# A re-planned transformer layer: new slot tables for five engines, two scan banks and two pv banks instead of three and one, and plainer loads

## The chip, the cores and the metric

The kernel runs on one core of a Trainium2 chip. The metric is device time in microseconds, the median of three runs. TensorE does matrix products into PSUM banks, ScalarE functions of one tensor (exponential, GELU, copies with a bias), VectorE reductions and operations on two tensors, GpSimd further elementwise work, and SyncE issues most of the DMAs in the order of its program. Each engine runs its own program in order; they wait for each other by semaphores.

## The reference

For each of 16 batch items, x is 256 x 256 (tokens by channels), the context is 256 x 256 too, and there are 16 heads of 16 channels:

```python
x_norm = modulate(_ln(x), shift_a, scale_a)
q, k, v = split(x_norm @ W_qkv + b_qkv)              # "x": self attention
x = x + gate_a[:, None] * (softmax(q k^T * scale) v @ W_proj + b_proj)
q_c = _ln(x) @ W_qc + b_qc                            # "y": cross attention
k_c, v_c = split(_ln(context) @ W_kvc + b_kvc)
x = x + softmax(q_c k_c^T * scale) v_c @ W_cproj + b_cproj
x_norm2 = modulate(_ln(x), shift_m, scale_m)
h = gelu(x_norm2 @ W_mlp1 + b_mlp1) @ W_mlp2 + b_mlp2
return x + gate_m[:, None] * h
```

The shifts, scales and gates are six slices of `silu(cond) @ W_mod + b_mod`.

## The kernel before, in words

The batch items go through a software pipeline. Step t (from -1 to 18) has two sections, A and B, of 16 slots each. Every slot of A handles one head pair position: a *scan* of the self attention of item t (scores of one head in [query, key] layout, line 641, from which VectorE takes the maximum of each row, `MX`, line 928) and a *score* of the cross attention of item t-2 (scores in the other layout, line 651, of which ScalarE takes the exponential into `P`, line 782). In B the scan is that of the cross attention of item t-1 and the score that of the self attention of item t. Scan and score matmuls use different halves of TensorE's rows and are issued alternately. The scan of a head runs a section ahead of its score, because the maximum must be known first: `max_x0`, `max_x1`, `max_y0`, `max_y1` turn eight heads' maxima by TensorE, ScalarE copies them to `MT`, and a DMA of SyncE puts them into one row of the stacked queries `QS`, so that the score matmul subtracts them (49 rows: 3 x 16 channels and one for the maximum).

Float32 operands are split into a high and a low part for TensorE's `f32r` kind. A projection (`q_x`, `k_x`, `q_y`, `k_y`; lines 545, 727, 844) goes to a PSUM bank, ScalarE writes its high part to `SQ` or `SK` (semaphore `s_hi`), VectorE the low part (`s_lo`), and SyncE stacks three copies for each of two row halves into `QS` and `KS`: six DMAs in `stack` (line 309), and for `q_y`, whose `QS_y` has one buffer, twice six in `half_stack` (line 323), for the heads of slots 0 to 7 (`q_y0`) and 8 to 15 (`q_y1`). The first slot of A on TensorE waits for `k_x` and `q_x`, the first of B for `k_y` and `q_y0`, slot 8 of B for `q_y1`; slots 0 and 8 of any section wait also for the maxima's row (`s_row`).

All other work is placed by hand-readable tables, one for each engine: an entry `("T_y", -1, 8)` under "A" means that, after slot 8 of section A, the engine issues task T_y for item t-1. `run` issues slot s, then the entries of slot s in the table's order. SyncE and GpSimd have no slots of their own, so for them only the order of the entries counts. The tasks on TensorE: `T_*` transposes of normed inputs (526), `up*` and `down*` the MLP (545, 584), `v_*` the values (555), `out_*` the output projections (575), `pv_*` the products of `P` and `V` for four heads (597). ScalarE alternates between exponential and GELU, and each change of function costs a table load, which stands in the trace under the line of the operation that follows. On VectorE, `pt`, `pn`, `po` turn and scale a half's attention output (852 to 872), `out_*` and `down*` add (880 to 896), `stats_*` are statistics (818), `norm_y` (829). GpSimd does roots (`root_y`), `norm_x`, `norm_c`, `norm_m`, the split of `T_x` and `T_m`, gates and sums. All four tables refer to the same chain for item t-1 in A: out_x, stats_y, root_y, norm_y, T_y, q_y, its loads, and the scan in the next B.

PSUM has eight banks: `NSCAN` for scans (TensorE waits before scan n for the reduction of scan n - NSCAN), two for scores (before score n for the exponential of n - 2), `NPV` for pv halves, and `NBANK` = 2, shared by all other results in the order of TensorE's table: each user waits until the user before the last one was read (`take`, `emptied`).

Of the kernel before, what the change touches and what calls it, by code (L numbers as in the profile page):

```python
# [19 lines left out]
NSCAN, NPV, NBANK = 3, 1, 2  # L20
# [6 lines left out]
    "A": [("max_y1", -2, 1), ("gate_a", 0, 5), ("gate_m", -3, 5), ("k_x", 1, 9), ("max_x0", 0, 12), ("q_y0", -1, 13),  # L27
          ("q_y1", -1, 13), ("x_in", 2, 14), ("q_x", 1, 15)],
    "B": [("max_x1", 0, 0), ("max_y0", -1, 1), ("out", -3, 4), ("k_y", 0, 6), ("c_in", 1, 14)],
}  # L30
PE_PLAN = {
    "A": [("up0a", -3, 0), ("up0b", -3, 0), ("up1a", -3, 0), ("up1b", -3, 0), ("pv_x3", -1, 0), ("max_y1", -2, 2),
          ("v_xa", 0, 2), ("v_xb", 0, 2), ("T_x", 1, 4), ("up2a", -3, 4), ("up2b", -3, 5), ("out_xa", -1, 5),
          ("out_xb", -1, 5), ("k_xa", 1, 7), ("k_xb", 1, 7), ("up3a", -3, 7), ("up3b", -3, 7), ("pv_y0", -2, 8),
          ("T_y", -1, 8), ("max_x0", 0, 8), ("pv_y1", -2, 9), ("q_ya", -1, 10), ("q_yb", -1, 10), ("q_xa", 1, 15),
          ("q_xb", 1, 15), ("pv_y2", -2, 15)],
    "B": [("pv_y3", -2, 0), ("max_x1", 0, 0), ("v_ya", -1, 1), ("down0a", -3, 3), ("v_yb", -1, 3), ("down0b", -3, 3),
          ("T_c", 0, 4), ("out_ya", -2, 4), ("out_yb", -2, 5), ("pv_x0", 0, 7), ("k_ya", 0, 7), ("k_yb", 0, 7),
          ("max_y0", -1, 9), ("pv_x1", 0, 9), ("T_m", -2, 12), ("down1a", -3, 12), ("down1b", -3, 12),
          ("pv_x2", 0, 14)],  # L40
}
ACT_PLAN = {
    "A": [("up0", -3, 0), ("up1", -3, 0), ("max_y1", -2, 1), ("v_x", 0, 2), ("T_x", 1, 4), ("up2", -3, 5),
          ("k_x", 1, 7), ("up3", -3, 7), ("T_y", -1, 8), ("max_x0", 0, 9), ("q_y", -1, 10), ("q_x", 1, 15)],
    "B": [("max_x1", 0, 0), ("v_y", -1, 3), ("T_c", 0, 4), ("k_y", 0, 7), ("max_y0", -1, 10), ("T_m", -2, 12)],
}
DVE_PLAN = {
    "A": [("pt_x1", -1, 0), ("pn_x1", -1, 1), ("po_x1", -1, 2), ("stats_c", 0, 4), ("out_x", -1, 5),
          ("stats_y", -1, 7), ("k_x", 1, 7), ("norm_y", -1, 7), ("T_y", -1, 8), ("pt_y0", -2, 10), ("q_y", -1, 11),
# [53 lines left out]
def build(nc, x, ctx_in, cond, bias, rows_in, bv_rows, wm1, wm2, wqk, wvx, wqc, wkvc, wo, wup, wdown, out):  # L103
# [8 lines left out]
    with es:  # L112
# [169 lines left out]
        def _(sp):  # L282
# [763 lines left out]
```

## Time and profile before

| | us |
|---|---|
| median of 3 runs | 996.11 (995.19 to 997.83) |
| the profiled execution | 997.83 |
| its span | 996.0 |
| TensorE busy in it | 897.4 |
| VectorE | 626.5 |
| ScalarE | 591.3 |
| GpSimd | 348.3 |

The span is the time from the first to the last instruction in the profile. Busy is the time in which at least one instruction of the engine ran; matmul ends are modelled, since matmuls are pipelined. The mean granted clock of TensorE over the span is 0.93 of full speed.

### The profile page before, as it was taken

How to read it: one execution, taken by the hardware profiler on the slowest of the kernel's cores; microseconds unless marked ns; L12 is line 12 of the kernel's file. 1: busy time of each engine (PE TensorE's matmuls, PEld its weight loads, DVE VectorE, ACT ScalarE, POOL GpSimd, SP SyncE). 2: the span in 40 equal slices, each digit the busy share in tenths (PEclk: the TensorE clock that was granted, in tenths of full speed). 3: DMA queues.
4: the chain of work that ended last, by engine and by line, in shares of the span. 5: the costliest groups of instructions: out<-in, count | busy, mean ns of one | idle time of the engine just before them, and what ended most of it. 6: DMA issues, size and time to landing. Idle time of an engine off the chain costs nothing.

```text
span 996.0 us, 19309 instructions
## 1 busy us (share of the span) xinstructions
PE 897.4 (90%) x7216; PEld 669.8 (67%) x7216; DVE 626.5 (63%) x1302; ACT 591.3 (59%) x1058; POOL 348.3 (35%) x398
## 2 busy tenths in 40 slices
PE   5487889899999999999989999999999898898777
PEld 5355566677677767676767767777767576665656
DVE  2537587767677677677676767767767667543320
ACT  2142557758495848576675849584857648372342
POOL 4604044334352605252433425250525332130312
PEclk9768699999999999999999999999999899797889
DMA  6664455435363543544343536344453413030001
GB/s 202 151 95 78 81 94 92 86 66 101 62 108 75 97 86 75 108 75 92 59 92 70 100 63 108 75 94 89 76 108 75 80 28 68 30 55 33 22 1 32
DMA packets 77311, 79.21 MB, mean 80 GB/s; under 512 B 9729, under 2 KB 71810, under 8 KB 76834
## 3 DMA queue, kind: packets, MB, share of 16 engines
q1 hardware_dynamic: 76930, 77.43, 40.9%
q8 instruction: 58, 0.95, 0.5%
q10 hardware_dynamic: 288, 0.54, 0.2%
q14 instruction: 35, 0.29, 0.1%
HBM read 22.82 MB, written 4.26 MB: 27 GB/s over the span
## 4 chain that ended last, share of the span: by engine, by line
PE 58%; ACT 22%; DVE 8%; issue 6%; POOL 2%; DMA 2%; SPq 1%; POOLq 0%; DVEq 0%; ACTq 0%
PE bank L545 14%; PE bank L584 11%; PE pv L597 9%; PE scan L641 9%; ACT P L782 6%; ACT L782 4%; PE score L651 4%; PE bank L575 3%; PE bank L555 3%; ACT L735 3%; ACT HH L735 3%; PE bank L526 3%; DVE MX_x L928 2%; ACT xm L709 2%; DVE SQ_y L844 1%
## 5 line engine op out<-in xcount | busy, mean ns | idle before, releaser
L782 ACT ACTIVATE P<-score 128x512 f32<-128x512 f32 x512 | 287.3, 595 | 161.1 <-PE score L651 154.8
L928 DVE TENSOR_REDUCE MX_y<-scan 128x2 fp32r<-128x512 f32 x256 | 168.0, 679 | 76.3 <-PE scan L641 76.2
L928 DVE TENSOR_REDUCE MX_x<-scan 128x2 fp32r<-128x512 f32 x256 | 166.4, 678 | 14.4 <-PE scan L641 14.3
L545 PE MATMUL bank<-xT_y,W 128*128 128x256 f32 x960 | 138.2, 296 | 4.5 <-DVE xT_y L836 3.8
L401 POOL TENSOR_TENSOR var_eps_m<-mv_m,eps 128x2 f32<-128x2 f32 x16 | 3.1, 194 | 371.4 <-DVE mv_m L822 371.4
L545 PEld LDWEIGHTS bank<-xT_y,W 128*128 128x128 f32 x960 | 124.1, 197 | 12.6 <-DVE xT_y L836 6.1
L641 PE MATMUL scan<-KS_y,QS_y 48*128 48x256 f32 x512 | 114.9, 330 | 17.2 <-issue 14.4
L584 PE MATMUL bank<-w_down,HH 128*128 128x256 f32 x512 | 126.8, 399 | 1.0 <-ACT HH L735 1.0
L651 PE MATMUL score<-QS_y,KS_y 49*128 49x256 f32 x512 | 111.0, 321 | 15.8 <-ACT P L782 15.8
L641 PEld LDWEIGHTS scan<-KS_y,QS_y 48*128 48x128 f32 x512 | 75.7, 196 | 70.7 <-issue 54.1
L641 PE MATMUL scan<-KS_x,QS_x 48*128 48x256 f32 x512 | 109.7, 324 | 14.7 <-DMA QS_x<-SQ_x 9.5
L651 PE MATMUL score<-QS_x,KS_x 49*128 49x256 f32 x512 | 112.8, 330 | 4.9 <-ACT P L782 3.9
L584 PEld LDWEIGHTS bank<-w_down,HH 128*128 128x128 f32 x512 | 98.9, 200 | 16.8 <-issue 1.5
L641 PEld LDWEIGHTS scan<-KS_x,QS_x 48*128 48x128 f32 x512 | 73.3, 192 | 49.9 <-issue 23.4
L651 PEld LDWEIGHTS score<-QS_y,KS_y 49*128 49x128 f32 x512 | 72.4, 189 | 25.9 <-ACT P L782 22.1
L651 PEld LDWEIGHTS score<-QS_x,KS_x 49*128 49x128 f32 x512 | 75.0, 198 | 11.6 <-ACT P L782 9.9
L597 PE MATMUL pv<-P,V_y 128*32 128x256 f32 x1024 | 77.5, 427 | 0.0
L896 DVE TENSOR_TENSOR y<-bank,gate_m 128x256 f32<-128x256 f32 x32 | 13.6, 424 | 100.4 <-PE bank L584 100.4
L597 PE MATMUL pv<-P,V_x 128*32 128x256 f32 x1024 | 71.1, 397 | 0.9 <-ACT P L782 0.9
L545 PE MATMUL bank<-xT_x,W 128*128 128x256 f32 x384 | 65.4, 331 | 5.9 <-POOL xT_x L430 5.9
L852 DVE STREAM_TRANSPOSE PT<-pv 128x512 f32<-128x512 f32 x64 | 45.3, 708 | 35.4 <-PE pv L597 35.4
L545 PEld LDWEIGHTS bank<-xT_x,W 128*128 128x128 f32 x384 | 58.2, 229 | 10.7 <-issue 3.9
(109 smaller groups left out, 1410.7 us busy)
## 6 DMA issues: line engine op xcount, KB each, us to landing
KS_x<-SK SPq DMA_DIRECT2D x96, 128.0 KB, 4.3
QS_x<-SQ_x SPq DMA_DIRECT2D x96, 128.0 KB, 4.7
KS_y<-SK SPq DMA_DIRECT2D x96, 128.0 KB, 4.3
QS_y<-SQ_y SPq DMA_DIRECT2D x192, 64.0 KB, 2.6
x_in<-in_x SPq DMA_DIRECT2D x16, 256.0 KB, 3.7
c_in<-in_ctx SPq DMA_DIRECT2D x16, 256.0 KB, 5.1
gate_a<-d_gate SPq DMA_DIRECT2D x16, 256.0 KB, 3.6
gate_m<-d_gate SPq DMA_DIRECT2D x16, 256.0 KB, 3.7
```

Of the source, the lines that this page charges most:

```text
L526: last = nc.tensor.transpose(to[:, c * N + a * 128:c * N + (a + 1) * 128], xn[k][:, a, c * 128:(c + 1) * 128], ident[:, :])
L545: last = nc.tensor.matmul(to[:, i * N:(i + 1) * N], w[p][:, c, (blk + i) * 128:(blk + i + 1) * 128], xT[k][:, q, c, :], start=(n == 0), st ...
L555: last = nc.tensor.matmul(to[:, a * H:(a + 1) * H], xT[k][:, p, c, a * 128:(a + 1) * 128], w[q][:, c, c0:c0 + H], start=(n == 0), stop=(n ...
L575: last = nc.tensor.matmul(to[:, a * H:(a + 1) * H], OT[:, half, a * 128:(a + 1) * 128], w[:, half, :], start=(half == 0), stop=(half == 1))
L584: last = nc.tensor.matmul(to[:, 0:H], HH[:, c, a * 128:(a + 1) * 128], w_down[:, c, :], start=(c == 0), stop=(c == FB - 1))
L597: last = nc.tensor.matmul(pv_bank[half % NPV][32 * j:32 * j + 32, g * N:(g + 1) * N], V[s][:, kb, head_of(half, g, j), :], P[:, (4 * grp + ...
L641: scanned = nc.tensor.matmul(scan_bank[n % NSCAN][:, i * N:(i + 1) * N], QS[s1][b1 % 2][row:row + 3 * HD, p, i * 128:(i + 1) * 128], KS[s1 ...
L651: scored = nc.tensor.matmul(score_bank[s % 2][:, i * N:(i + 1) * N], KS[s2][b2 % 2][row:row + 3 * HD + 1, p, i * 128:(i + 1) * 128], QS[s2 ...
L735: last = nc.scalar.activation(HH[:, 2 * u + i, :], src[:, i * N:(i + 1) * N], ACT.Gelu_apprx_tanh, bias=bias_cols[:, col:col + 1])
L782: nc.scalar.activation(P[:, s % 8, :, :].rearrange("p a n -> p (a n)"), score_bank[s % 2][:, :], ACT.Exp, scale=SCALE).then_inc(s_exp, 1)
L852: nc.vector.transpose(PT[:, :, :, :].rearrange("p a b c -> p (a b c)"), pv_bank[half % NPV][:, :])\
L928: nc.vector.tensor_reduce(MX[s1][:, half, :, par, p], scan_bank[n % NSCAN][:, :].rearrange("p (a n) -> p a n", a=NB), AXIS.X, ALU.max, neg ...
```

## The change

The tables of all five engines are written anew. The number of scan banks goes from three to two, that of pv banks from one to two. In `stack` and `half_stack` SyncE waits for the low part (`s_lo`) before the first DMA, where before it waited for the high part, issued the DMAs of the high part and then waited for the low one; the order of the six DMAs is by row half first. `maxima` issues two DMAs of four rows each, one for each row half, instead of one DMA with a strided target; the waits on `s_row` count 32 instead of 16.

```diff
@@ -17,45 +17,44 @@
 EPS = 1e-6
 SCALE = HD ** -0.5
 HI, LO = 0, 1
-NSCAN, NPV, NBANK = 3, 1, 2
+NSCAN, NPV, NBANK = 2, 2, 2
 FIRST, LAST = -1, B + 2
 
 
 
 
 SP_PLAN = {
-    "A": [("max_y1", -2, 1), ("gate_a", 0, 5), ("gate_m", -3, 5), ("k_x", 1, 9), ("max_x0", 0, 12), ("q_y0", -1, 13),
-          ("q_y1", -1, 13), ("x_in", 2, 14), ("q_x", 1, 15)],
-    "B": [("max_x1", 0, 0), ("max_y0", -1, 1), ("out", -3, 4), ("k_y", 0, 6), ("c_in", 1, 14)],
+    "A": [("gate_a", 0, 3), ("max_y1", -2, 3), ("gate_m", -3, 4), ("x_in", 2, 7), ("k_x", 1, 11), ("max_x0", 0, 12),
+          ("q_y0", -1, 12), ("q_y1", -1, 13), ("q_x", 1, 15)],
+    "B": [("c_in", 1, 0), ("max_x1", 0, 0), ("max_y0", -1, 1), ("k_y", 0, 4), ("out", -3, 15)],
 }
 PE_PLAN = {
-    "A": [("up0a", -3, 0), ("up0b", -3, 0), ("up1a", -3, 0), ("up1b", -3, 0), ("pv_x3", -1, 0), ("max_y1", -2, 2),
-          ("v_xa", 0, 2), ("v_xb", 0, 2), ("T_x", 1, 4), ("up2a", -3, 4), ("up2b", -3, 5), ("out_xa", -1, 5),
-          ("out_xb", -1, 5), ("k_xa", 1, 7), ("k_xb", 1, 7), ("up3a", -3, 7), ("up3b", -3, 7), ("pv_y0", -2, 8),
-          ("T_y", -1, 8), ("max_x0", 0, 8), ("pv_y1", -2, 9), ("q_ya", -1, 10), ("q_yb", -1, 10), ("q_xa", 1, 15),
-          ("q_xb", 1, 15), ("pv_y2", -2, 15)],
-    "B": [("pv_y3", -2, 0), ("max_x1", 0, 0), ("v_ya", -1, 1), ("down0a", -3, 3), ("v_yb", -1, 3), ("down0b", -3, 3),
-          ("T_c", 0, 4), ("out_ya", -2, 4), ("out_yb", -2, 5), ("pv_x0", 0, 7), ("k_ya", 0, 7), ("k_yb", 0, 7),
-          ("max_y0", -1, 9), ("pv_x1", 0, 9), ("T_m", -2, 12), ("down1a", -3, 12), ("down1b", -3, 12),
-          ("pv_x2", 0, 14)],
+    "A": [("up0a", -3, 0), ("up1a", -3, 0), ("up0b", -3, 0), ("up1b", -3, 0), ("pv_x3", -1, 1), ("max_y1", -2, 1),
+          ("v_xa", 0, 2), ("v_xb", 0, 2), ("T_x", 1, 2), ("up2a", -3, 3), ("up2b", -3, 5), ("out_xa", -1, 5),
+          ("out_xb", -1, 5), ("k_xa", 1, 7), ("k_xb", 1, 7), ("up3a", -3, 7), ("pv_y0", -2, 7), ("up3b", -3, 7),
+          ("T_y", -1, 8), ("max_x0", 0, 9), ("pv_y1", -2, 9), ("q_ya", -1, 10), ("q_yb", -1, 10), ("q_xa", 1, 11),
+          ("q_xb", 1, 12), ("pv_y2", -2, 15)],
+    "B": [("pv_y3", -2, 1), ("max_x1", 0, 1), ("v_ya", -1, 1), ("v_yb", -1, 1), ("down0a", -3, 2), ("down0b", -3, 4),
+          ("out_ya", -2, 4), ("out_yb", -2, 4), ("T_c", 0, 5), ("pv_x0", 0, 6), ("k_ya", 0, 7), ("k_yb", 0, 7),
+          ("max_y0", -1, 9), ("pv_x1", 0, 9), ("T_m", -2, 11), ("down1a", -3, 11), ("down1b", -3, 13),
+          ("pv_x2", 0, 15)],
 }
 ACT_PLAN = {
-    "A": [("up0", -3, 0), ("up1", -3, 0), ("max_y1", -2, 1), ("v_x", 0, 2), ("T_x", 1, 4), ("up2", -3, 5),
-          ("k_x", 1, 7), ("up3", -3, 7), ("T_y", -1, 8), ("max_x0", 0, 9), ("q_y", -1, 10), ("q_x", 1, 15)],
-    "B": [("max_x1", 0, 0), ("v_y", -1, 3), ("T_c", 0, 4), ("k_y", 0, 7), ("max_y0", -1, 10), ("T_m", -2, 12)],
+    "A": [("up0", -3, 0), ("up1", -3, 0), ("max_y1", -2, 1), ("v_x", 0, 2), ("T_x", 1, 2), ("up2", -3, 5),
+          ("k_x", 1, 6), ("up3", -3, 7), ("T_y", -1, 7), ("q_y", -1, 10), ("max_x0", 0, 10), ("q_x", 1, 11)],
+    "B": [("max_x1", 0, 0), ("v_y", -1, 0), ("T_c", 0, 5), ("k_y", 0, 7), ("max_y0", -1, 8), ("T_m", -2, 11)],
 }
 DVE_PLAN = {
-    "A": [("pt_x1", -1, 0), ("pn_x1", -1, 1), ("po_x1", -1, 2), ("stats_c", 0, 4), ("out_x", -1, 5),
-          ("stats_y", -1, 7), ("k_x", 1, 7), ("norm_y", -1, 7), ("T_y", -1, 8), ("pt_y0", -2, 10), ("q_y", -1, 11),
-          ("pn_y0", -2, 12), ("q_x", 1, 15), ("po_y0", -2, 15)],
-    "B": [("pt_y1", -2, 2), ("pn_y1", -2, 2), ("po_y1", -2, 2), ("down0", -3, 3), ("T_c", 0, 5), ("out_y", -2, 5),
-          ("stats_m", -2, 5), ("k_y", 0, 8), ("pt_x0", 0, 9), ("down1", -3, 11), ("pn_x0", 0, 13),
-          ("stats_x", 2, 15), ("po_x0", 0, 15)],
+    "A": [("pt_x1", -1, 0), ("stats_c", 0, 2), ("pn_x1", -1, 3), ("po_x1", -1, 3), ("out_x", -1, 5),
+          ("stats_y", -1, 6), ("k_x", 1, 7), ("norm_y", -1, 7), ("T_y", -1, 8), ("pt_y0", -2, 10), ("q_y", -1, 11),
+          ("q_x", 1, 13), ("pn_y0", -2, 14), ("po_y0", -2, 15)],
+    "B": [("pt_y1", -2, 0), ("pn_y1", -2, 0), ("po_y1", -2, 0), ("down0", -3, 3), ("out_y", -2, 4), ("T_c", 0, 5),
+          ("stats_m", -2, 5), ("k_y", 0, 9), ("pt_x0", 0, 10), ("down1", -3, 13), ("pn_x0", 0, 14), ("po_x0", 0, 14),
+          ("stats_x", 2, 14)],
 }
 POOL_PLAN = {
-    "A": [("gate", -1, 11), ("norm_x", 1, 11), ("T_x", 1, 11), ("x_bias", 0, 14), ("root_y", -1, 14),
-          ("x2_bias", -3, 15)],
-    "B": [("norm_c", 0, 5), ("norm_m", -2, 7), ("x1_bias", -1, 12), ("sum0", -3, 14), ("T_m", -2, 14),
+    "A": [("norm_x", 1, 0), ("gate", -1, 2), ("T_x", 1, 3), ("root_y", -1, 7), ("x_bias", 0, 9), ("x2_bias", -3, 10)],
+    "B": [("norm_c", 0, 0), ("norm_m", -2, 9), ("T_m", -2, 9), ("sum0", -3, 15), ("x1_bias", -1, 15),
           ("sum1", -3, 15)],
 }
 BANKED = {"up0", "up1", "up2", "up3", "max_x0", "max_x1", "max_y0", "max_y1", "out_x", "out_y", "T_c", "T_y", "T_x",
@@ -297,28 +296,23 @@
             def stack(which, s, b):
 
                 src, dst, parts = {"q": (SQ[s], QS[s][b % 2], (HI, HI, LO)), "k": (SK, KS[s][b % 2], (HI, LO, HI))}[which]
-                sp.wait_ge(s_hi[f"{which}_{s}"], b + 1)
+                sp.wait_ge(s_lo[f"{which}_{s}"], b + 1)
                 if b >= 2:
                     sp.wait_ge(s_score_full, SCORES[s, b - 2] + NH)
-                for part in (HI, LO):
-                    if part == LO:
-                        sp.wait_ge(s_lo[f"{which}_{s}"], b + 1)
-                    for c in (c for c in range(3) if parts[c] == part):
-                        for par in range(2):
-                            row = 64 * par + HD * c
-                            sp.dma_start(dst[row:row + HD, :, :].bitcast(fp32),
-                                         src[:, part, par, :].bitcast(fp32)).then_inc(s_load[f"{which}_{s}"], 16)
+                for par in range(2):
+                    for c, part in enumerate(parts):
+                        row = 64 * par + HD * c
+                        sp.dma_start(dst[row:row + HD, :, :].bitcast(fp32),
+                                     src[:, part, par, :].bitcast(fp32)).then_inc(s_load[f"{which}_{s}"], 16)
 
             def half_stack(half, b):
 
                 if half == 0:
-                    sp.wait_ge(s_hi["q_y"], b + 1)
+                    sp.wait_ge(s_lo["q_y"], b + 1)
                 if b >= 1:
                     sp.wait_ge(s_score_full, SCORES["y", b - 1] + PAIRS * (half + 1))
-                for c, part in enumerate((HI, HI, LO)):
-                    if half == 0 and part == LO:
-                        sp.wait_ge(s_lo["q_y"], b + 1)
-                    for par in range(2):
+                for par in range(2):
+                    for c, part in enumerate((HI, HI, LO)):
                         row = 64 * par + HD * c
                         sp.dma_start(QS["y"][b % 2][row:row + HD, 4 * half:4 * half + 4, :].bitcast(fp32),
                                      SQ["y"][64 * half:64 * half + 64, part, par, :].bitcast(fp32))\
@@ -326,8 +320,10 @@
 
             def maxima(s, half, b):
                 sp.wait_ge(s_MT[s][half], b + 1)
-                sp.dma_start(QS[s][b % 2][3 * HD:3 * HD + 65:64, 4 * half:4 * half + 4, :].bitcast(fp32),
-                             MT[half][:, :].bitcast(fp32)).then_inc(s_row[s][half], 16)
+                for par in range(2):
+                    row = 64 * par + 3 * HD
+                    sp.dma_start(QS[s][b % 2][row:row + 1, 4 * half:4 * half + 4, :].bitcast(fp32),
+                                 MT[half][4 * par:4 * par + 4, :].bitcast(fp32)).then_inc(s_row[s][half], 16)
 
             def load_gate_a(b):
                 if b > 0:
@@ -632,7 +628,7 @@
                     if scans is not None and s1 == "y" and s % PAIRS == 0:
                         pe.wait_ge(s_load[f"q_y{s // PAIRS}"], LOADS * (b1 + 1))
                     if scores is not None and s % PAIRS == 0:
-                        pe.wait_ge(s_row[s2][s // PAIRS], 16 * (b2 + 1))
+                        pe.wait_ge(s_row[s2][s // PAIRS], 32 * (b2 + 1))
                     for i in range(NB):
                         if scans is not None:
                             n, row = scans + s, 64 * (1 - par)
@@ -748,9 +744,9 @@
 
             def maxima(s, half, b):
                 if s == "x":
-                    wait(act, s_row["y"][half], 16 * (b - 1))
+                    wait(act, s_row["y"][half], 32 * (b - 1))
                 else:
-                    act.wait_ge(s_row["x"][half], 16 * min(b + 2, B))
+                    act.wait_ge(s_row["x"][half], 32 * min(b + 2, B))
                 src = full(act, f"max_{s}{half}", b)
                 nc.scalar.activation(MT[half][:, :], src[0:PAIRS, 0:N], ACT.Copy).then_inc(s_MT[s][half], 1)
```

## Rows read from the trace of the kernel before

**Rows 1.** The page's busy shares, and its slices: tenths busy

```profile
PE 897.4 (90%) x7216; PEld 669.8 (67%) x7216; DVE 626.5 (63%) x1302; ACT 591.3 (59%) x1058; POOL 348.3 (35%) x398
...
PE   5487889899999999999989999999999898898777
```

**Rows 2.** Timeline of VectorE: start, length, line, operation, tiles, idle before it

```profile
457.17 0.69 DVE L836 TENSOR_TENSOR xT_y<-bank,xT_y 128x512 fp32r<-128x512 f32 x1 [1.60 <-ACT xT_y L699]
...
511.26 0.69 DVE L836 TENSOR_TENSOR xT_y<-bank,xT_y 128x512 fp32r<-128x512 f32 x1 [1.61 <-ACT xT_y L699]
```

**Rows 3.** Windows: length, busy us by engine, mean clock, DMA share, GB/s

```profile
491.00:521.00 30.00, 27.00 (x254) 21.22 (x252) 23.78 (x52) 25.02 (x44) 13.00 (x15) 1.00 0.57 105
521.00:545.40 24.40, 24.25 (x206) 17.50 (x207) 15.31 (x31) 11.85 (x23) 8.64 (x10) 1.00 0.31 58
...
437.30:491.40 54.10, 52.23 (x454) 39.02 (x452) 38.68 (x81) 36.82 (x66) 21.18 (x25) 0.97 0.48 84
```

**Rows 4.** Chain of waits, 503 to 546: start, length, what

```profile
512.10 1.67 PE bank L545 x12
...
519.56 1.28 issue
...
538.18 0.60 ACT P L782
```

**Rows 5.** Timeline of SyncE's queue, and the page's DMA row of QS_y

```profile
506.63 3.81 SPq L309 DMA_DIRECT2D KS_x<-SK  x6
511.90 0.55 SPq L329 DMA_DIRECT2D QS_x<-MT  x1
514.74 8.30 SPq L323 DMA_DIRECT2D QS_y<-SQ_y  x12
...
QS_y<-SQ_y SPq DMA_DIRECT2D x192, 64.0 KB, 2.6
```

**Rows 6.** Timeline of TensorE: pv, two slots in a row, one slot and pv, three slots

```profile
464.88 1.94 PE L597 MATMUL pv<-P,V_y 128*32 128x256 f32 x16
...
503.23 0.38 PE L641 MATMUL scan<-KS_x,QS_x 48*128 48x256 f32 x1
...
503.90 0.86 PE L545 MATMUL bank<-xT_x,W 128*128 128x256 f32 x5
...
506.96 0.38 PE L641 MATMUL scan<-KS_x,QS_x 48*128 48x256 f32 x1
...
507.39 1.07 PE L597 MATMUL pv<-P,V_y 128*32 128x256 f32 x16
...
537.61 0.38 PE L641 MATMUL scan<-KS_y,QS_y 48*128 48x256 f32 x1
...
539.25 0.66 PE L526 MATMUL bank<-ident,xn_y 128*128 128x128 f32 x4
```

**Rows 7.** Timeline of ScalarE

```profile
508.78 1.28 ACT L782 ACT_TABLE_LOAD   x1
510.07 0.60 ACT L782 ACTIVATE P<-score 128x512 f32<-128x512 f32 x1
510.56 0.59 ACT L699 ACTIVATE xT_y<-bank 128x512 fp32r<-128x512 f32 x1
...
511.52 0.36 ACT L755 ACTIVATE MT<-bank 8x256 fp32r<-8x256 f32 x1
...
514.61 2.97 ACT L782 ACTIVATE P<-score 128x512 f32<-128x512 f32 x5
```

**Rows 8.** Timeline of VectorE, reductions, SK, xn_y, SQ_y

```profile
504.05 1.28 DVE L928 TENSOR_REDUCE MX_x<-scan 128x2 fp32r<-128x512 f32 x2
...
506.71 0.88 DVE L844 SCALAR_TENSOR_TENSOR SK<-bank,bias_cols,SK 128x256 fp32r<-128x256 f32 x2 [0.44 <-ACT SK L727]
507.50 1.54 DVE L829 TENSOR_SCALAR xn_y<-x,mv_y,rstd_y 128x256 f32<-128x256 f32 x2
...
514.84 0.86 DVE L844 SCALAR_TENSOR_TENSOR SQ_y<-bank,bias_cols,SQ_y 128x256 fp32r<-128x256 f32 x2
```

## The prediction

> **What bounds the kernel now.** I read the page's busy shares and slices first. TensorE is busy 897.4 of 996.0 us, and in the slices of the steady part its digit is 9 everywhere [rows 1]; no other engine passes 63%. So TensorE looks like the bound, but it is not quite. One period of the pipeline (an A section and a B section) is 54.1 us: VectorE's write of the low part of xT_y comes at 457.17 and again at 511.26 [rows 2]. The windows split that period [rows 3]: in A (491 to 521) TensorE is busy 27.00 of 30.00 us, in B (521 to 545.4) 24.25 of 24.40. About 3 us of each A is idle, B has almost none. A third view, the chain of waits, says what ends A [rows 4]: ScalarE's copy of xT_y, VectorE's xT_y, TensorE's q_y (512.10), later 1.28 us of "issue" (519.56) that end with a scan at 520.84, the first slot of B. The profile names no engine for that gap, but the queue does: the section's first slot waits for the loads of q_y0. SyncE issues 12 loads of QS_y from 514.74 [rows 5]; at the pace of the six of KS_x (3.81 us, 0.635 each [rows 5]) the first six, which are q_y0, are issued by 518.5; the slot starts 2.4 us later, which fits the 2.6 us to landing [rows 5]. So the loop is: start of A, out_x, statistics and xn_y, T_y, q_y, its loads, start of B; and from there TensorE alone until the next A.
>
> **The plans, section A.** I hold the start of this A where it is in the trace, let the new order run from there, and compare the times on that loop.
>
> *Up to xn_y.* The same TensorE tasks stand ahead of out_x, but the slots among them are cut apart: a single slot takes 0.43 us (506.96 to 507.39), two in a row 0.67 (503.23 to 503.90) [rows 6]. Before, slots 15 and 0, 1 and 2, 3 and 4 ran as pairs; after, only 4 and 5 (6 and 7 stay a pair). That is one more group and a somewhat later start, +0.3 on out_x. ScalarE is nearly full here (25.02 of A's 30.00 us [rows 3]); up to the last GELU, which ends at 508.78 when a table load begins [rows 7], the new order has the same work, so I take no gain. stats_y goes ahead of one reduction (0.64, half of the 1.28 at 504.05 [rows 8]), but xn_y does not follow it: xn_y at 507.50 starts when SK ends (506.71 + 0.88) [rows 8], and SK waits for TensorE. k_x is one exponential earlier on ScalarE, worth 0.1 at most. GpSimd's root_y, now ahead of x_bias, gives nothing for the same reason. Sum: xn_y ends at 509.25 instead of 509.04, +0.2.
>
> *T_y and slot 10.* The T_y copy moves ahead of the exponential of slot 8 and so ahead of the table load (1.28 us) that the exponential needs. It starts when the four transposes end (xn_y at 509.25, then 0.66 as in [rows 6], and 0.1 for the signals), at 510.0 instead of 510.56 [rows 7], a gain of 0.6. The load then starts at 510.55 and not at 508.78, and the exponential of slot 8 ends at 512.45, where it ended at 510.67. TensorE has slot 9, max_x0 and pv_y1 meanwhile (to 511.55), then slot 10, which needs the score bank of slot 8: it starts at 512.5, q_y at 512.9. Before, q_y started at 512.10 [rows 4]. Net +0.8. This is the term with least certainty, since a gain and a loss meet in it: the bounds are -0.6 (slot 10 held by nothing) and +1.3 (the whole load uncovered).
>
> *The queue.* Before, the first load went out when ScalarE had written q_y's high part, 2.6 us after TensorE began q_y (514.74 [rows 5] for 512.10 [rows 4]), and the four high ones covered VectorE's low part, 0.86 us at 514.84 [rows 8]. Now the high part is written at 515.5, and all six wait for the low one: +0.95 with the semaphore. Yet a second thing takes its place. ScalarE's max_x0 now stands behind q_y, so MT is written at about 515.8 (before at 511.52 [rows 7], when the queue was free), and SyncE has max_x0 ahead of q_y0, now as two DMAs. One takes 0.55 [rows 5], so the pair holds the queue until 517.05, and q_y0's low part has long been there. The six loads end at 520.85, land at 523.2: slot 0 of B comes at 523.2, not 520.84. From the end of q_y on this is +1.55, whereof 0.95 would be lost by the new wait alone. Bounds: 0.95 (the maxima's transfer not in the way) and 2.2 (each issue also 0.1 longer).
>
> The new q_x tasks between slots 11 and 12 fill time in which TensorE waited for exponentials (five in 2.97 us from 514.61 [rows 7]); but q_xa itself waits for MT's bank, and slots 14 and 15 for exponentials behind SQ_x. TensorE reaches the end of pv_y2 at about 521.4, inside the wait for the loads. No gain, no loss. A: +0.8 + 1.55 = +2.35.
>
> **Section B.** It is TensorE-bound, so what counts is its idle. There is one place: three slots in a row (537.61 to 539.25, 1.64 us for 0.43 + 2 x 0.24 = 0.91 of work) where the third waits for the exponential at 538.18 [rows 4, 6]. After, the slots run in pairs with T_m, down1a and down1b between them. Gain 0.74. The number of groups is the same (ten). x_in, c_in and out change places on SyncE: out goes last, behind k_y, which frees k_y; gate_a comes first and waits for the gate; all of these had microseconds of slack. T_m on GpSimd comes ahead of x1_bias and sum0: also off the loop. max_x1 goes behind twelve loads of q_y, six of q_x and c_in: from 517.05 on 18 x 0.635 + 0.6 + 1.2 = 13.2 us and 2.6 of landing, so it is there at 532.9; B's slot 10 was at 537.6 [rows 6], slot 8 stands 2 us ahead of it, and B starts 2.4 later, so it is needed at 538.
>
> **Banks.** With two scan banks a slot needs the reduction two slots before, not three. In the new order each long stretch of VectorE (xn_y 1.54, SK 0.88, xT_y behind 1.61 of waiting [rows 8, 2]) stands where TensorE has other tasks before the next but one slot. I find no slot late by more than 0.1, and take 0; the ends are -0 and +0.7 a period, a reduction's length (half of 1.28 [rows 8]). The second pv bank removes a wait that the trace of before doesn't show: 0.
>
> **Sum.** +2.35 - 0.74 = +1.6 us a period. There are 16 q_y, hence 15 periods: +24 us. A term for the clock comes on top. In the windows one period has a mean clock of 0.97, the next 1.00 [rows 3]; the difference, 0.03 of 54.1, is 1.6 us of TensorE's full speed lost, and the pv group at 464.88 shows it at the lower of the two levels, 1.2 GHz: 1.94 us instead of 1.07 [rows 6]. Both periods last 54.1 us, so the wait for q_y0's loads hid the loss. After, the idle ahead of B is longer; if the low clock reaches into B, nothing hides it. Bounds 0 and 1.6 a period, I take 0.15, since most of a low stretch would still lie where A waits: +2 in all. The fill and drain of the pipeline I take as unchanged. The profiled execution took 997.83 us for its span of 996.0; the median of the runs is 996.11. From the median: 996 + 24 + 2 = 1022.
>
> The rows show a table load of 1.28 us at 508.78 and the next activation at 510.07, so 0.01 between them [rows 7]. The Trainium skill (ScalarE: Activation LUTs, "What ACT_TABLE_LOAD costs") adds a drain of about 1.38 us to each load of about 1.28. By that rule the exponential behind the T_y copy would come 1.38 later still, and the sum would be about 1043. The trace here contradicts it.
>
> **Rivals.** *The new wait isn't felt to its full size:* if MT is ready before q_y's copy, or slot 10 isn't late, only 0.95 of the queue's term stays, against 0.74 won in B: +0.2 a period, 999. For it: the loop has two places with bounds of both signs. Against: the order on ScalarE is fixed, max_x0 behind q_y. *Faster:* the earlier T_y copy (0.6) and stats_y (0.6) and B's 0.74 are all collected, and only the wait for the low part is paid: -1.0 a period, 981. It decides where TensorE gets to q_y at 511.1, before the exponential of slot 8; the program order, slot 10 ahead of q_y, speaks against it. *The clock:* each period has a stretch at the low level in B: +1.6 more, 15 x 3.2 = 48, 1044. For it: the idle ahead of B grows by more than half a microsecond and B has no slack. *Two scan banks:* VectorE's reductions become late in both sections, +0.7 more a period, 1033.
>
> **Chances.** Forecast 0.55 (its own range 1012 to 1031), little felt 0.12, faster 0.07, clock 0.14, banks 0.12. The range that holds 8 of 10: 1004 to 1042. What can be told from no change is about 0.3%, 3 us. Faster by more 0.07, within 0.05, slower 0.88.
>
> **What would show it.** In the trace after: a period of 55.5 to 56.5 us between two writes of xT_y; six q_y0 loads issued right behind two MT transfers, about 2.3 us after the end of q_y on TensorE; a gap of 1.5 us or more ahead of B's slot 0; the exponential of slot 8 behind the T_y copy and a load; no idle at slots 10 to 12 of B. The forecast is wrong if B's slot 0 doesn't wait for the loads, if q_y on TensorE comes as early as before, or if B grows.

## The result and the profile after

The changed kernel takes 1062.62 us (median of 4 runs, 1058.76 to 1063.86), the kernel before 995.65 in the same session: ratio 1.066, 95% interval 1.063 to 1.070. The forecast was slower, 1022 (1004 to 1042). The sign was right, the size was not: 67 us instead of 26, outside the range.

The page's busy shares and slices of the kernel after (as in [rows 1]):

```profile
PE 931.7 (88%) x7216; PEld 678.6 (64%) x7216; DVE 641.7 (61%) x1302; ACT 590.2 (56%) x1058; POOL 349.7 (33%) x398
...
PE   5587889899898989899998989898999989797877
...
PEclk9567688999898989999899989899998999898888
```

TensorE does the same 7216 matmuls and is "busy" 34 us longer, in a span 63 us longer. A digit of 8 in the steady part marks a slice with waits in it, and the granted clock, the last line, falls to 8 in one slice out of three or four. The changed kernel is four lines shorter from the loads on, so its L832 is L836 of the kernel before. One period, as the VectorE timeline answers [rows 2]:

```profile
554.56 0.69 DVE L832 TENSOR_TENSOR xT_y<-bank,xT_y 128x512 fp32r<-128x512 f32 x1 [0.91 <-PE bank L560]
...
613.47 0.69 DVE L832 TENSOR_TENSOR xT_y<-bank,xT_y 128x512 fp32r<-128x512 f32 x1 [0.91 <-PE bank L560]
```

58.9 us, against 54.1. The windows of two periods, A from 593.2 and from 651.5, B from 626.0 and from 684.4 (columns as in [rows 3]):

```profile
593.20:626.00 32.80, 29.00 (x248) 21.44 (x245) 23.32 (x49) 24.66 (x42) 13.33 (x15) 0.96 0.36 75
626.00:651.50 25.50, 25.50 (x204) 18.36 (x204) 16.05 (x32) 11.89 (x24) 7.71 (x9) 0.92 0.47 82
651.50:684.40 32.90, 29.51 (x252) 21.71 (x244) 23.55 (x49) 24.94 (x43) 13.45 (x16) 0.95 0.36 74
684.40:710.10 25.70, 25.56 (x206) 18.23 (x206) 16.23 (x32) 12.12 (x24) 7.82 (x9) 0.93 0.54 84
```

Both parts are longer. A is 32.8 instead of 29.5 us. B is 25.5 to 25.7 instead of 24.5, although TensorE has next to no idle in it: its mean clock is 0.92 to 0.93 where it was 1.00 [rows 3], and 0.08 of 25.5 us is 2.0 us of full speed lost.

Where A's time goes is read from three timelines of the period that starts at 593.2: ScalarE and VectorE around T_y (answering [rows 7] and [rows 8]), GpSimd beside them, and SyncE's queue (answering [rows 5]).

```profile
608.95 0.60 ACT L778 ACTIVATE P<-score 128x512 f32<-128x512 f32 x1
609.57 1.28 ACT L731 ACT_TABLE_LOAD   x1
610.86 0.84 ACT L731 ACTIVATE HH<-bank,bias_cols 128x256 f32<-128x256 f32 x2
612.77 0.60 ACT L695 ACTIVATE xT_y<-bank 128x512 fp32r<-128x512 f32 x1 [1.06 <-PE bank L522]
613.38 1.28 ACT L778 ACT_TABLE_LOAD   x1
614.68 1.78 ACT L778 ACTIVATE P<-score 128x512 f32<-128x512 f32 x3
617.57 0.84 ACT L723 ACTIVATE SQ_y<-bank,bias_cols 128x256 fp32r<-128x256 f32 x2 [1.11 <-PE bank L541]
618.30 0.36 ACT L751 ACTIVATE MT<-bank 8x256 fp32r<-8x256 f32 x1
...
609.96 2.00 DVE L825 TENSOR_SCALAR xn_y<-x,mv_y,rstd_y 128x256 f32<-128x256 f32 x2
...
618.52 0.87 DVE L840 SCALAR_TENSOR_TENSOR SQ_y<-bank,bias_cols,SQ_y 128x256 fp32r<-128x256 f32 x2
...
609.24 1.28 POOL L441 TENSOR_TENSOR x_bias<-x_in,gate_a 128x512 f32<-128x512 f32 x1
610.49 1.31 POOL L458 TENSOR_TENSOR x_bias<-x,gate_m 128x512 f32<-128x512 f32 x1
...
618.68 1.32 SPq L325 DMA_DIRECT2D QS_x<-MT  x2
620.11 7.64 SPq L317 DMA_DIRECT2D QS_y<-SQ_y  x12
```

Three things stand here. ScalarE waits 1.06 us for the transposes of T_y, copies, and only then loads the table (613.38) for the exponential of slot 8, which so ends at 615.28. VectorE's xn_y takes 2.00 us, where it took 1.54, beside two GpSimd instructions in a row. And the two maxima DMAs hold the queue until 620.0, 0.6 us past the low part of q_y, which VectorE has written by 619.4. TensorE shows the same places as its idle:

```profile
612.02 0.66 PE L522 MATMUL bank<-ident,xn_y 128*128 128x128 f32 x4 [0.84 <-DVE xn_y L825]
...
615.33 0.38 PE L647 MATMUL score<-QS_y,KS_y 49*128 49x256 f32 x1 [0.60 <-ACT P L778]
...
615.76 1.70 PE L541 MATMUL bank<-xT_y,W 128*128 128x256 f32 x12
...
618.71 0.97 PE L541 MATMUL bank<-xT_x,W 128*128 128x256 f32 x6 [0.82 <-ACT MT L751]
...
622.49 0.38 PE L647 MATMUL score<-QS_y,KS_y 49*128 49x256 f32 x1 [0.92 <-ACT P L778]
...
623.45 1.93 PE L593 MATMUL pv<-P,V_y 128*32 128x256 f32 x16
...
626.00 0.55 PE L637 MATMUL scan<-KS_y,QS_y 48*128 48x256 f32 x1 [0.62 <-issue]
627.16 1.93 PE L593 MATMUL pv<-P,V_y 128*32 128x256 f32 x16
```

Two pv groups take 1.93 us instead of 1.07, as in [rows 6] at the lower level. The first, at 623.45, is still in A; the last line is inside B. The clock's own record has the low level from 623.30 to 630.13.

To compare all kernels I worked out, from the traces, the means over nine middle periods (columns: the loop's four steps in A, from slot 0 to VectorE's xT_y, from there to ScalarE's SQ_y, to the first q_y0 load, to slot 0 of B; then the lengths of A and B, and the time at the low clock in B; all in us a period). They are of the one profiled execution of each kernel, which need not be the median one: it took 1039.3 us with pv twice, for a median of 1044.9.

| kernel | median us | to xT_y | to SQ_y | to load | to B | A | B | low in B |
|---|---|---|---|---|---|---|---|---|
| before | 995.7 | 19.86 | 2.62 | 0.86 | 6.20 | 29.54 | 24.50 | 0.07 |
| after | 1062.6 | 20.28 | 4.09 | 2.54 | 5.97 | 32.88 | 25.85 | 4.38 |
| tables alone | 1034.4 | 20.29 | 4.10 | 1.77 | 5.92 | 32.08 | 25.05 | 2.58 |
| all but the tables | 1059.8 | 20.03 | 2.62 | 1.85 | 6.60 | 31.10 | 27.32 | 1.34 |
| before, 2+2 banks | 1044.0 | 20.03 | 2.62 | 0.86 | 7.02 | 30.54 | 26.77 | 0.08 |
| after, 3+1 banks | 1059.7 | 20.29 | 4.10 | 2.54 | 5.93 | 32.86 | 25.59 | 3.80 |
| after, early loads | 1056.9 | 20.29 | 4.10 | 2.54 | 6.07 | 33.00 | 25.77 | 4.20 |
| after, one maxima DMA | 1043.3 | 20.28 | 4.10 | 1.85 | 5.90 | 32.14 | 25.34 | 3.23 |
| after, both of these | 1036.5 | 20.29 | 4.10 | 1.77 | 5.87 | 32.02 | 24.70 | 1.80 |
| after, max_x0 first | 1054.7 | 20.29 | 4.10 | 1.85 | 5.94 | 32.18 | 25.77 | 4.19 |
| after, pv twice | 1044.9 | 20.29 | 4.10 | 2.54 | 6.22 | 33.15 | 23.94 | 0.07 |
| tables, old GpSimd order | 1021.1 | 19.39 | 4.10 | 1.77 | 5.87 | 31.12 | 24.07 | 0.38 |
| before, new B lists | 982.7 | 19.99 | 2.62 | 0.87 | 6.23 | 29.70 | 24.12 | 0.47 |

### The profile page after: what moved, and what is told of

Same layout as the page of the kernel before. It is cut to its first block, busy times and chain, and to the rows that moved or that the text cites. A ratio compares the mean times of both kernels' runs of the same rounds, so it can differ in the third digit from the quotient of the medians.

```text
span 1059.2 us, 19372 instructions
## 1 busy us (share of the span) xinstructions
PE 931.7 (88%) x7216; PEld 678.6 (64%) x7216; DVE 641.7 (61%) x1302; ACT 590.2 (56%) x1058; POOL 349.7 (33%) x398
## 4 chain that ended last, share of the span: by engine, by line
PE 73%; ACT 8%; DVE 7%; issue 6%; DMA 2%; SPq 1%; POOL 1%; ACTq 0%; POOLq 0%; DVEq 0%
PE bank L541 17%; PE scan L637 12%; PE pv L593 11%; PE bank L580 10%; PE score L647 6%; PE bank L551 6%; PE bank L571 5%; PE bank L522 4%; DVE xn_y L825 3%; ACT P L778 2%; ACT L778 2%; PE bank L560 2%; ACT SK L723 1%; DVE SK L840 1%; SPq L305 1%
## 5 line engine op out<-in xcount | busy, mean ns | idle before, releaser
L924 DVE TENSOR_REDUCE MX_x<-scan 128x2 fp32r<-128x512 f32 x256 | 171.3, 681 | 71.8 <-PE scan L637 71.8
L647 PE MATMUL score<-QS_y,KS_y 49*128 49x256 f32 x512 | 122.2, 334 | 26.1 <-ACT P L778 25.9
L637 PE MATMUL scan<-KS_x,QS_x 48*128 48x256 f32 x512 | 127.7, 349 | 18.3 <-DMA QS_x<-SQ_x 9.8
L541 PE MATMUL bank<-xT_y,W 128*128 128x256 f32 x960 | 141.0, 295 | 0.5 <-ACT HH L731 0.5
L637 PEld LDWEIGHTS scan<-KS_x,QS_x 48*128 48x128 f32 x512 | 79.4, 200 | 63.0 <-issue 36.5
L580 PEld LDWEIGHTS bank<-w_down,HH 128*128 128x128 f32 x512 | 95.5, 196 | 18.6 <-ACT HH L731 1.2
L593 PE MATMUL pv<-P,V_y 128*32 128x256 f32 x1024 | 88.3, 475 | 0.0
L647 PEld LDWEIGHTS score<-QS_x,KS_x 49*128 49x128 f32 x512 | 78.0, 206 | 7.1 <-ACT P L778 4.7
L541 PEld LDWEIGHTS bank<-xT_x,W 128*128 128x128 f32 x384 | 53.2, 207 | 22.2 <-ACT MT L751 14.1
L731 ACT ACTIVATE HH<-bank,bias_cols 128x256 f32<-128x256 f32 x128 | 51.9, 471 | 14.0 <-PE bank L541 13.7
```

The lines of the kernel that those rows point to most:

```text
L541: last = nc.tensor.matmul(to[:, i * N:(i + 1) * N], w[p][:, c, (blk + i) * 128:(blk + i + 1) * 128], xT[k][:, q, c, :], start=(n == 0), st ...
L580: last = nc.tensor.matmul(to[:, 0:H], HH[:, c, a * 128:(a + 1) * 128], w_down[:, c, :], start=(c == 0), stop=(c == FB - 1))
L593: last = nc.tensor.matmul(pv_bank[half % NPV][32 * j:32 * j + 32, g * N:(g + 1) * N], V[s][:, kb, head_of(half, g, j), :], P[:, (4 * grp + ...
L637: scanned = nc.tensor.matmul(scan_bank[n % NSCAN][:, i * N:(i + 1) * N], QS[s1][b1 % 2][row:row + 3 * HD, p, i * 128:(i + 1) * 128], KS[s1 ...
L647: scored = nc.tensor.matmul(score_bank[s % 2][:, i * N:(i + 1) * N], KS[s2][b2 % 2][row:row + 3 * HD + 1, p, i * 128:(i + 1) * 128], QS[s2 ...
L731: last = nc.scalar.activation(HH[:, 2 * u + i, :], src[:, i * N:(i + 1) * N], ACT.Gelu_apprx_tanh, bias=bias_cols[:, col:col + 1])
```

## The experiments

Medians of separate sessions differ by a few us for the kernel before (991.8 to 996.4), so a difference is held against its own session's ratio.

### The tables, and everything but the tables

`b_plans` is the kernel before with all five new tables; `b_rest` is the kernel before with the other edits, of the banks, of `stack`, `half_stack` and `maxima`, and of the waits on `s_row`:

```diff
-NSCAN, NPV, NBANK = 3, 1, 2
+NSCAN, NPV, NBANK = 2, 2, 2
...
```

> The kernel before with the five new tables alone: three scan banks, one pv bank, the loads that start on the high part and the single maxima DMA stay. Theory one (the tables carry the loss, by a longer loop in A and by the low clock in B behind it): about 1035 to 1050, some two thirds or more of the 67 us between 995.7 and 1062.6, with a period near 57.5. Rival (banks, waits and the second maxima DMA carry it, and the tables alone would be near neutral): 990 to 1010, a period near 54.

> The kernel before with everything of the change but the tables: two scan banks, two pv banks, all loads behind the low part, two maxima DMAs. Theory one: the wait for the low part delays the first slot of B by 0.95 us a period, and the second maxima DMA costs nothing since it is issued before q_y is ready: 1010 to 1018. Rival (two scan banks hurt in an order that was made for three): 1035 or more, with waits of scans for reductions grown from 36 us in total.

1034.4 (ratio 1.045, 1.036 to 1.054) and 1059.8 (1.070, 1.062 to 1.078). The first fell just below the theory's range and far from the rival's. The second missed it: 1010 to 1018 was expected, and the rival holds. Held against the kernel before of their session (992.3), the parts cost 42 and 67 us, and both together cost 67, so they are no sum. In `b_rest` the first load leaves 1.85 us behind SQ_y instead of 0.86: 0.99 a period, which is the forecast's 0.95 for the wait for the low part, and some 15 us. The rest is told by the banks alone.

### The banks, in either order

`b_banks` is the kernel before with the first edit above only; `a_banks` is the changed kernel with that line undone.

> The kernel before with two scan banks and two pv banks and nothing else of the change. Theory (in the old tables a scan runs into reductions that stand behind VectorE's wait for xT_y, as TensorE's 65 us of waiting for reductions in the run of everything but the tables shows, against 6 in the kernel before): most of that run's loss, 1035 to 1050. Rival (it was the wait for the low part): 1000 to 1012.

> The changed kernel with three scan banks and one pv bank. Theory one: scans that wait for reductions are not on the loop: 1056 to 1063. Rival (the two scan banks hold TensorE up): a gain of half a microsecond or more a period, 1052 or less.

1044.0 (1.050, 1.045 to 1.056) and 1059.7 (1.071, 1.063 to 1.078). The banks of the change cost 48 us in the old tables and nothing that can be told in the new ones. The edit also gives pv a second bank; the waits below are for scans. The waits (who for whom, us in total, times, longest) of the kernel before with two scan banks:

```profile
PE scan L641 <- DVE MX_x L928: 34.5, 50, 3.2
PE scan L641 <- DVE MX_y L928: 31.9, 59, 2.2
```

66 us of TensorE's matmuls waiting for reductions, against 5.9 in the kernel before and 12.8 in the changed one (the 36 of the expectation for `b_rest` counts weight loads too). A grows by 1.0 us a period and B by 2.3 (26.77 for 24.50). Taken slot by slot, some 26 of the 66 us lie at slots 13 to 15 of A and some 22 at slots 11, 12 and 14 of B. There the old tables have slots in a row with nothing between them: 11 to 15 in A, 10 to 12 and 13 to 14 in B. In the new tables the longest such run is three, slots 13 to 15 of A, where the changed kernel waits 1.7 us. So the tables and the banks belong together, and the bank edit explains none of the loss of the whole.

### The queue ahead of q_y0

`a_loads` restores `stack` and `half_stack` in the changed kernel, `a_max1` the single DMA of `maxima`, `a_lm` both:

```diff
-                for par in range(2):
-                    row = 64 * par + 3 * HD
-                    sp.dma_start(QS[s][b % 2][row:row + 1, 4 * half:4 * half + 4, :].bitcast(fp32),
-                                 MT[half][4 * par:4 * par + 4, :].bitcast(fp32)).then_inc(s_row[s][half], 16)
+                sp.dma_start(QS[s][b % 2][3 * HD:3 * HD + 65:64, 4 * half:4 * half + 4, :].bitcast(fp32),
+                             MT[half][:, :].bitcast(fp32)).then_inc(s_row[s][half], 16)
...
```

> The changed kernel with the loads of before, which start on the high part. Theory one: SyncE's queue holds the two maxima DMAs ahead of q_y0 until 620.0 in the profiled period, while the low part is done at 619.4, so the earlier start is blocked by the maxima and gains only some 0.1 us a period: 1056 to 1062. Rival (the wait for the low part is what costs in B's start): 0.95 a period, 1048 or less.

> The changed kernel with the loads and the single maxima DMA of before; two scan banks stay. It differs from the run of the new tables alone (1034) only by the banks. Theory (loads and maxima are one obstacle: q_y0 waits for whichever of the low part and the two maxima DMAs ends last, so undoing one gives little and undoing both gives 0.9 to 1.4 us a period and the clock behind it): 1030 to 1042. Rival (the banks make the 28 us between 1034 and 1062): 1050 or more.

> The changed kernel with the single maxima DMA of before; the loads still wait for the low part. Theory (two obstacles in front of the same six loads): the queue is free at 619.3 of the profiled period, the low part is there at 619.4, so q_y0 starts 0.6 earlier: with few low stretches fewer 1046 to 1056; both undone gave 1036, the loads alone 1057. Rival (the second maxima DMA is the whole of the queue's term): 1034 to 1042.

1056.9 (1.069, 1.061 to 1.077), 1036.5 (1.042, 1.038 to 1.047) and 1043.3 (1.053, 1.049 to 1.057). The first two fell where their theories had them. The third missed: 1046 to 1056 was expected, its rival 1034 to 1042, and it came between them. `a_lm` is `b_plans` with other banks, and the two agree within 2 us, which says once more that the banks do nothing in the new tables. The table has why the others differ: with the early loads alone the first q_y0 load still leaves 2.54 us after SQ_y, behind the two maxima DMAs; with one maxima DMA it leaves at 1.85; with both at 1.77. The second maxima DMA, not the wait for the low part, is the obstacle, as the forecast's working had it. But 0.7 to 0.8 us a period is 10 to 12 us of 15 periods, and 19 and 26 were won. The rest goes with the last column: less time at the low clock in B.

`a_maxq` leaves the DMAs and moves ScalarE's copy of the maxima:

```diff
-("T_y", -1, 7), ("q_y", -1, 10), ("max_x0", 0, 10), ("q_x", 1, 11)]
+("T_y", -1, 7), ("max_x0", 0, 10), ("q_y", -1, 10), ("q_x", 1, 11)]
```

> The changed kernel with one entry of ScalarE's table moved: max_x0 ahead of q_y instead of behind it. Theory: the maxima DMAs leave before q_y is ready and q_y0 starts behind its low part, 0.66 us earlier, and q_xa no longer waits 0.9 us for MT's bank: 0.7 us a period and some of the low clock, 1040 to 1052. Rival (the queue's order is no matter once the low part is waited for): 1058 to 1063.

1054.7 (1.0595, 1.0545 to 1.0645), between what was expected, 1040 to 1052, and the rival's 1058 to 1063. The load leaves at 1.85 and A lasts 32.18, the same as with one maxima DMA (32.14), and yet the two kernels differ by 11 us. One has 4.19 us a period at the low clock in B, the other 3.23, and their B's differ by 0.43 us, some 6 of the 11.

### The clock, by added work

`a_fill` computes pv_y1 and pv_y2 twice into the same bank, `b_fill` and `v2f` (below) only pv_y2:

```diff
-                for kb in range(NB):
-                    for j in range(4):
+                for _ in range(2 if s == "y" and grp in (1, 2) else 1):
+                    for kb in range(NB):
+                        for j in range(4):
...
```

> The changed kernel, but the pv groups 1 and 2 of the cross attention (pv_y1 and pv_y2 of section A) are computed twice into the same bank, 2 x 1.0 us of extra TensorE work a period, placed in the two waits ahead of slot 10 and ahead of the first slot of B. Theory (most of what the forecast lacked is the low clock that follows A's idle and runs on into B): the granted clock in B is nearer to 1.00 and the time falls although work was added: 1030 to 1050. Rival (the clock does not follow from this idle, the loss is all waiting): the time stays, 1060 to 1066, or grows by up to 2 us a period, 1095.

> The kernel before with pv_y2 of section A computed twice, 1.0 us of extra TensorE work in the 1.3 us of waiting ahead of B. Theory (in the kernel before the low stretches fall where A waits for q_y0's loads anyway, so there is nothing to win): 993 to 1002. Rival (such work shortens any of these kernels, whatever waits): 985 or less.

`a_fill` takes 1044.9 (1.052, 1.047 to 1.057): 2 us of work more in each period, and 18 us less in all. Two B sections and an A between them:

```profile
555.10:579.01 23.91, 23.91 (x205) 17.37 (x205) 16.20 (x32) 12.12 (x24) 7.83 (x9) 1.00 0.54 89
579.01:611.83 32.82, 29.58 (x281) 22.25 (x278) 23.33 (x49) 24.61 (x42) 13.32 (x15) 1.00 0.34 75
611.83:635.75 23.92, 23.92 (x206) 17.36 (x206) 16.19 (x32) 12.11 (x24) 7.83 (x9) 1.00 0.59 89
```

A is no shorter than after (32.82 here for 32.80, in the mean 33.15 for 32.88), so nothing was won there; B is 23.9 at a clock of 1.00. The changed kernel's own trace has one such B among those behind the nine: 23.90 us, with no time at the low clock. The same trick in the kernel before gives 995.4, ratio 1.005 (1.002 to 1.007): no gain, since there the low stretches fall into A's waits (2.58 us a period in A, 0.07 in B). So the clock in B is worth 1.9 us a period (25.85 less 23.94).

In the timeline above the clock fell at 623.30, behind gaps of 0.84, 0.60, 0.82 and 0.92 us in the 12 us before. The Trainium skill (TensorE: Matmul & The Clock Gate, "Why this matters for your kernels") warns of long idle gaps of TensorE between bursts of matmuls. The trace differs from it in this: no gap ahead of the fall was as long as a microsecond.

### GpSimd beside xn_y

`p_pool` has the new tables, but GpSimd's of before (root_y behind x_bias).

> The kernel with the new tables alone (1034), with GpSimd's table of before put back. Theory: with the new order of GpSimd its x_bias and x2_bias run beside VectorE's xn_y, which takes 2.00 us for 1.54; with the old one it takes 1.54 again, the T_y copy comes 0.45 earlier, and the table load and slot 10 behind it as well: 0.45 a period, 7 us, and some low stretches fewer, 1020 to 1030. Rival (xn_y's length is hidden behind the load on ScalarE): 1033 to 1036, no change.

1021.1 (1.031, 1.027 to 1.036): 13 us better than the tables alone. VectorE's xn_y and GpSimd's work beside it in this kernel:

```profile
583.46 1.04 DVE L829 TENSOR_SCALAR xn_y<-x,mv_y,rstd_y 128x256 f32<-128x256 f32 x2
...
582.06 0.71 POOL L403 TENSOR_TENSOR rstd_y<-var_eps_y,minus_half 128x2 f32<-128x2 f32 x1
582.74 1.28 POOL L462 TENSOR_TENSOR x_bias<-x,gate_m 128x512 f32<-128x512 f32 x1
```

and in the kernel `v1`, described next, where no large GpSimd instruction stands there:

```profile
510.84 0.73 DVE L828 TENSOR_SCALAR xn_y<-x,mv_y,rstd_y 128x256 f32<-128x256 f32 x2
...
510.63 0.20 POOL L400 TENSOR_TENSOR var_eps_c<-mv_c,eps 128x2 f32<-128x2 f32 x1
510.91 0.70 POOL L402 TENSOR_TENSOR rstd_c<-var_eps_c,minus_half 128x2 f32<-128x2 f32 x1
```

The kernel before has one large GpSimd instruction beside its xn_y, which runs from 507.50 to 509.04 [rows 8]:

```profile
507.30 1.27 POOL L462 TENSOR_TENSOR x_bias<-x,gate_m 128x512 f32<-128x512 f32 x1
```

So the same two instructions take 0.73 us with no large GpSimd instruction beside them, 1.04 with 0.56 us of one, 1.54 with 1.07 us of one, and 2.00 with 1.84 us of two. Taken singly, an instruction of xn_y ends 0.15 us behind the end of the large GpSimd instruction beside it in each of the three kernels: 584.17 behind 584.02 (`p_pool`), 508.72 behind 508.57 (before), 611.96 behind 611.81 (after). The Trainium skill (SBUF — State Buffer, "Terms") has VectorE and GpSimd share a port pair which one holds for a whole instruction while the other "fully blocks". For xn_y beside large instructions the trace agrees. It does not for the small one in `v1`: GpSimd's rstd_c ran 0.70 us from 510.91, and the second instruction of xn_y kept its 0.40 us. Slot 0 of A to xT_y falls by 0.90 us, about the 0.96 by which xn_y is shorter.

### Section B, and a version that beats both

`b_btab` is the kernel before with the five new lists for B. `v1` keeps the old B and shortens A's loop; `v2` has both; `v2f` adds one more pv_y2:

```
 PE    A: -("q_ya", -1, 10), ("q_yb", -1, 10), ("q_xa", 1, 15), ("q_xb", 1, 15)
          +("q_ya", -1, 9), ("q_yb", -1, 9), ("q_xa", 1, 11), ("q_xb", 1, 11)
 ACT   A: -("T_y", -1, 8), ("q_y", -1, 10), ("q_x", 1, 15)
          +("T_y", -1, 7), ("q_y", -1, 9), ("q_x", 1, 13)
 DVE   A: -("pt_y0", -2, 10), ("q_y", -1, 11)
          +("pt_y0", -2, 9), ("q_y", -1, 10)
 POOL  A: -("x2_bias", -3, 15)
       B: +("x2_bias", -3, 5)   (behind norm_c)
 PE    B: -("pv_x2", 0, 15)
          +("pv_x2", 0, 14)     (v2 only)
```

> The kernel before with the new lists for section B in all five tables, those for A as they were. Theory (the forecast's term for B was right, and the loss of the tables is in A): B loses its 0.74 us of idle, and the time falls by up to 11 us: 983 to 990. Rival (the new B costs too): 996 or more.

> The kernel before with its own banks, loads and B, and the loop of A shortened: ScalarE's T_y copy ahead of the table load, GpSimd's x2_bias out of xn_y's way (to B, behind norm_c), q_y on TensorE ahead of slot 10 instead of behind it, q_x behind slot 11. Theory (A ends with q_y0's loads, so what brings q_y forward shortens the period): q_y starts 1.4 us earlier, 15 periods: 970 to 980. Rival (TensorE is the bound after all): 990 or more.

> The same with the new lists for section B on top (pv_x2 after slot 14, so that slot 15 and the next A's slot 0 stay together). Theory: the gains add, 0.7 us more a period: 960 to 972. Rival (B's gain is not real or is lost at the seam): no better than the run without them.

> The fastest kernel so far (976) with pv_y2 computed twice, in the 2.4 us of waiting ahead of B. Theory (its periods last 51.8 us where the clock stays and 54.2 or more where the low level runs on into B, so work in the wait pays): 960 to 972. Rival (B is not touched by what TensorE does in the wait): 974 to 985.

`b_btab` takes 982.7 (0.991, 0.987 to 0.995), about as much less as forecast, but not where forecast. Its B is 0.38 us shorter and its A 0.16 longer, so a period gains 0.22. Of the 9.9 us between the two spans none is won by the end of the nine periods, where `b_btab` is 0.2 us behind; all come behind them, where the next B lasts 25.4 us for 29.0 at less low clock (3.4 us for 10.1). What makes the end of the program shorter is not shown. `v1` missed: 1000.6 (1.007, 1.004 to 1.011) where 970 to 980 was expected. Its A is shorter by 1.1 us in the mean (28.45), the shortest by 1.4, but B went from 24.50 to 26.50, with 4.56 us a period at the low clock. `v2` took 976.1 (0.984, 0.979 to 0.988), which missed its 960 to 972 but beats `b_btab`; of the 20.0 us between its span and that of the kernel before, 5.3 are won by the end of the nine periods and the rest behind them. `v2f` took 967.5 (0.975, 0.972 to 0.979), the fastest of all. Windows of a B of `v2` with a low stretch, and of one of `v2f`:

```profile
569.89:595.44 25.55, 25.55 (x206) 18.17 (x207) 16.29 (x32) 11.64 (x23) 8.06 (x10) 0.93 0.52 95
```

```profile
566.72:590.73 24.01, 24.01 (x206) 17.46 (x207) 16.28 (x32) 11.63 (x23) 8.05 (x10) 1.00 0.54 101
```

The same B, 1.5 us shorter at the full clock; in the mean of nine periods it is 24.18 us for 25.04. That points the same way as `a_fill`, but the intervals of the two ratios still touch.

## Why the prediction was wrong

By its own terms, per period of the middle (forecast, then measured as means of nine):

| term | forecast | measured |
|---|---|---|
| to the start of q_y's copy (xn_y, T_y, slot 10) | +0.8 | +1.89 (0.42 + 1.47) |
| queue and landing, to slot 0 of B | +1.55 | +1.45 (1.68 - 0.23) |
| B's idle | -0.74 | -0.60 (23.90 at the full clock, for 24.50) |
| clock in B | +0.15 | +1.95 |
| sum | +1.75 | +4.7 |

15 x 4.7 is 70; the span grew by 63.2. The nine periods make 42.2 of it, what stands ahead of them 24.5, and the end is 3.5 us shorter. So the fill, which the forecast took as unchanged with the drain, was not: at slot 0 of the second A the changed kernel is already 8.4 us behind (131.0 for 122.7).

**The clock** is the step that failed most: "I take 0.15, since most of a low stretch would still lie where A waits". It had the mechanism, its bound of 1.6 and a rival of 1044 at 0.14, and chose the wrong end; even the bound was short by 0.35. The time at the low clock grew from 2.6 us a period, nearly all in A, to 5.7, of which 4.4 in B: more of it, and behind the wait. `a_fill` shows the term by itself: 1.8 of the 2.9 us a period by which the forecast fell short.

**q_y's start** was mis-sized by 1.1. Order and mechanism were as described: T_y's copy, the load, the exponential of slot 8, slot 10, q_y. But out_x came 0.76 later and not 0.3 (11.91 us from slot 0 to the end of the out_x matmuls before, 12.66 after):

```profile
491.39 0.28 PE L641 MATMUL scan<-KS_x,QS_x 48*128 48x256 f32 x1
...
501.41 1.89 PE L575 MATMUL bank<-w_gated,OT 128*128 128x256 f32 x8
...
593.18 0.38 PE L637 MATMUL scan<-KS_x,QS_x 48*128 48x256 f32 x1
...
603.95 1.89 PE L571 MATMUL bank<-w_gated,OT 128*128 128x256 f32 x8
```

There is no wait in either stretch, so the cut groups cost more than the forecast's one group. And xn_y took 0.46 longer, where the forecast said that root_y ahead of x_bias "gives nothing". It looked at what GpSimd waited for, not at what runs beside VectorE once GpSimd no longer waits. So T_y's copy, forecast 0.6 earlier, came 0.4 later.

**The queue** was right in mechanism and size: the maxima DMAs, behind q_y's copy, were in the way, and the wait for the low part did not show beside them. Of the signs that the forecast named, the period is 58.7 and not 55.5 to 56.5, and the gap ahead of B's slot 0 was 1.5 to 2.2 us in five of the nine periods only; in the other four the low clock began in A, ahead of pv_y2 or in it, and the gap was 0.36 to 0.90. **B's idle** and **the banks** were right as well for the change as a whole; that the banks cost 48 us in the old tables was not foreseen when the experiment was laid out.

What stays open: which of A's gaps lowers the clock. Two runs take one gap away and disagree. `p_pool` has no wait of 0.83 us ahead of T_y's transposes, and against the tables alone its low clock falls from 2.58 to 0.38 us a period in B, and from 0.84 to none in A. `a_maxq` has no wait of 0.82 us ahead of q_x, and against the changed kernel it keeps 4.19 of 4.38 us in B and has more in A (2.63 for 1.31). A period of `p_pool`, its A with 2.8 us of idle and the clock at full speed throughout:

```profile
566.68:597.54 30.86, 28.03 (x248) 21.26 (x245) 23.25 (x49) 24.64 (x42) 13.06 (x15) 1.00 0.35 76
597.54:621.44 23.90, 23.90 (x204) 17.35 (x204) 16.40 (x33) 12.12 (x24) 8.21 (x10) 1.00 0.54 93
```

So idle time alone does not settle it, and each of these is one execution. The cost of the cut groups (0.76 us) was read, not tested.

## What to carry to other kernels

An idle of TensorE can cost twice when a stretch in which TensorE is the bound follows it: price the wait, and then the next stretch at the lower clock. Before an order is changed, look at both sides of each moved instruction: what it frees, and what large instruction of GpSimd then runs beside VectorE's on the critical loop. Tables of this kind are made for a set of banks; a bank or a table moved alone says little of the two together.

## What the runs showed that was not expected

Work that computes nothing new made one kernel faster by 18 us (1062.6 to 1044.9), a second probably, by some 9 (976.1 to 967.5, with intervals that touch), and a third no faster (995.4). And a kernel with a shorter loop in A (`v1`) was slower, since its time at the low clock, 0.4 us a period in A and 4.6 in B, then fell into B.
